# A recommender forward pass: one buffer set per batch tile, all gathers in one run, the pair work behind them

## The diff under test

`gathered`, `emb`, `pairs`, `z1` and the accumulator get one copy per tile. The gathers no longer wait for the interactions. During the gathers TensorE does the transposes and the field products; the interactions of all tiles, the moves, the pair products and the layers follow the last gather. The interactions of odd tiles use the two banks of the transposes. Layer 2 still runs in two parts, layers 3 and 4 once for the whole batch. The weight loads after the first wait each for a gathered group of tile 0.

```diff
-        gathered = sb("gathered", [P, NF, D])
+        gathered = sb("gathered", [P, TILES, NF, D])
...
-        emb = sb("emb", [P, P, PLACES])
-        pairs = sb("pairs", [P, SLOTS, P])
-        z1 = sb("z1", [P, H1])
+        emb = sb("emb", [P, B, PLACES])
+        pairs = sb("pairs", [P, TILES, SLOTS, P])
+        z1 = sb("z1", [P, TILES, H1])
...
-        acc = ps("acc", [P, H1])
         inter = [ps(f"inter{i}", [P, 512]) for i in range(2)]
-        bank_a, bank_b, bank_c = (ps(f"bank_{x}", [P, 512]) for x in "abc")
+        acc = [ps(f"acc{t}", [P, H1]) for t in range(TILES)]
...
+        def inter_banks(t):
+            return turned if t % 2 else inter
...
             for g in range(W_GROUPS):
+                if g:
+                    c0, c1 = GROUPS[g - 1]
+                    sp.wait_ge(group_in[0][g - 1], 2 * (c1 - c0) * 16)
                 groups = slice(g * W_GROUP, (g + 1) * W_GROUP)
                 sp.dma_start(w[:, groups, :], w1[:, groups, :]).then_inc(w_in[g], 16)
...
-                if t:
-                    pool.wait_ge(inter_done, 2 * t)
                 for g, (c0, c1) in enumerate(GROUPS):
...
             def interactions(t):
-                pe.wait_ge(dense_placed, t + 1)
-                kept(t, 2)
-                kept(t, 3)
+                if t == 0:
+                    pe.wait_ge(dense_placed, 1)
+                kept(LAST, 2)
+                kept(LAST, 3)
+                if t >= 2:
+                    moved(t - 2)
...
             for t in range(TILES):
                 turn(t, 0)
-                kept(t, 0)
-                field_products(t, 0)
-                turn(t, 1)
-                turn(t, 2)
-                kept(t, 1)
-                turn(t, 3)
-                interactions(t)
+                if t:
+                    field_products(t - 1, NG - 1)
                 for g in range(1, NG):
-                    field_products(t, g)
-                pair_product(t)
-                if t < LAST:
-                    z1_to_features(t, [(0, K1)], [bank_c])
-                if t == LAST - 1:
-                    layer2(early, LAST - 1, [[(m, k) for m in range(2) for k in range(K1)]], (bank_a, bank_b))
-                    layer3(early, 0, bank_c)
-                    layer4(early, 0, bank_a)
-            z1_to_features(LAST, Z1_STEPS, (bank_a, bank_b, bank_c))
-            layer2(late, LAST, LAYER2_STEPS, (bank_a, bank_b))
-            layer3(late, 1, turned[0])
-            layer4(late, 1, turned[1])
+                    turn(t, g)
+                    if t < LAST or g < NG - 1:
+                        field_products(t, g - 1)
+            interactions(0)
+            interactions(1)
+            field_products(LAST, NG - 2)
+            field_products(LAST, NG - 1)
+            pair_product(0)
+            interactions(2)
+            z1_to_features(0, at_once)
+            pair_product(1)
+            interactions(3)
+            z1_to_features(1, at_once)
+            pair_product(2)
+            z1_to_features(2, at_once)
+            pair_product(3)
+            layer2(early, 2, [[(m, k) for m in range(2) for k in range(K1)]], (acc[0], acc[1]))
+            z1_to_features(3, Z1_STEPS)
+            layer2(late, 3, LAYER2_STEPS, (acc[2], turned[1]))
+            layer3(whole, 1, inter[0])
+            layer4(whole, 0, inter[1])
```

More of the change, by code:

```diff
@@ L40 @@
 Z1_STEPS = [(0, 1), (1, 2), (2, 4)]
-STEPS = len(Z1_STEPS)
 K1 = H1 // P
@@ L103, in build @@
         turned = [ps(f"turned{i}", [P, 512]) for i in range(2)]
-        acc = ps("acc", [P, H1])
         inter = [ps(f"inter{i}", [P, 512]) for i in range(2)]
-        bank_a, bank_b, bank_c = (ps(f"bank_{x}", [P, 512]) for x in "abc")
-        dense_mm1, dense_mm2 = bank_a[0:D, :], bank_b[0:D, :]
+        acc = [ps(f"acc{t}", [P, H1]) for t in range(TILES)]
+        dense_mm1, dense_mm2 = inter[0][0:D, :], inter[1][0:D, :]
         idx_in = sem("idx_in")
@@ L121, in build @@
         ones_set = sem("ones_set")
-        group_in = [sem(f"group_in{g}") for g in range(NG)]
+        group_in = [[sem(f"group_in{t}_{g}") for g in range(NG)] for t in range(TILES)]
         group_turned = sem("group_turned")
@@ L143, in build, with tile_of, evens, odds @@
         block = ctx.enter_context(nc.Block())
-        def evens(g):
+        def tile_of(t):
+            return slice(t * P, (t + 1) * P)
+        def evens(t, g):
             c0, c1 = GROUPS[g]
-            return emb[:, :, EVEN_PLACE + c0:EVEN_PLACE + c1].rearrange("p b c -> p c b")
-        def odds(g):
+            return emb[:, tile_of(t), EVEN_PLACE + c0:EVEN_PLACE + c1].rearrange("p b c -> p c b")
+        def odds(t, g):
             c0, c1 = GROUPS[g]
             if g == 2:
-                return emb[0:D, :, 0:2 * SLOTS].rearrange("p b (h s) -> p h s b", s=SLOTS)[:, :, 4:6, :]
+                return emb[0:D, tile_of(t), 0:2 * SLOTS].rearrange("p b (h s) -> p h s b", s=SLOTS)[:, :, 4:6, :]
             first = ODD_PLACES[c0]
-            return emb[0:D, :, first:first + c1 - c0].rearrange("p b c -> p c b")
+            return emb[0:D, tile_of(t), first:first + c1 - c0].rearrange("p b c -> p c b")
         def turned_odds(g):
@@ L165, in turned_all, with move @@
             return turned[g % 2][:, 0:(c1 - c0) * P].rearrange("p (c b) -> p c b", b=P)
-        def move(copy, k, quads):
+        def inter_banks(t):
+            return turned if t % 2 else inter
+        def move(copy, t, k, quads):
             b0, b1 = BANK_FROM[k:k + 2]
+            bank = inter_banks(t)[k]
             for j in quads:
@@ L172, in move @@
                     top = QUAD_SLOTS[q]
-                    src = inter[k][QUAD * j:QUAD * j + PLACES, 0:(b1 - b0) // 4 * PLACES] \
+                    src = bank[QUAD * j:QUAD * j + PLACES, 0:(b1 - b0) // 4 * PLACES] \
                         .rearrange("p (n g) -> p n g", g=PLACES)[:, :, SLOTS * q:SLOTS * q + top]
-                    dst = pairs[QUAD * q:QUAD * q + PLACES, 0:top, b0:b1] \
+                    dst = pairs[QUAD * q:QUAD * q + PLACES, t, 0:top, b0:b1] \
                         .rearrange("p s (n j) -> p n s j", j=4)[:, :, :, j]
@@ L178, in move, with z1_bank @@
             return last
+        def z1_bank(t, step):
+            return (inter[0], inter[1], turned[0])[step] if t == LAST else acc[t]
         @block.sync
@@ L184, in _ @@
             for g in range(W_GROUPS):
+                if g:
+                    c0, c1 = GROUPS[g - 1]
+                    sp.wait_ge(group_in[0][g - 1], 2 * (c1 - c0) * 16)
                 groups = slice(g * W_GROUP, (g + 1) * W_GROUP)
                 sp.dma_start(w[:, groups, :], w1[:, groups, :]).then_inc(w_in[g], 16)
-            sp.wait_ge(y_done, 2)
+            sp.wait_ge(y_done, 1)
             sp.dma_start(out, y[:]).then_inc(y_out, 16)
@@ L204, in _ @@
                         pool.indirect_dma_start(
-                            out=gathered[:, s, :], out_offset=None, in_=tables,
+                            out=gathered[:, t, s, :], out_offset=None, in_=tables,
                             in_offset=bass.IndirectOffsetOnAxis(ap=rows[:, t, s:s + 1], axis=0),
-                        ).then_inc(group_in[g], 16)
+                        ).then_inc(group_in[t][g], 16)
         @block.tensor
@@ L221, in turn @@
                 c0, c1 = GROUPS[g]
-                pe.wait_ge(group_in[g], (t + 1) * 2 * (c1 - c0) * 16)
+                pe.wait_ge(group_in[t][g], 2 * (c1 - c0) * 16)
+                if g >= 2:
+                    kept(t, g - 2)
+                elif t:
+                    kept(t - 1, g + 2)
                 for c in range(c0, c1):
                     mm = nc.tensor.transpose(turned[g % 2][:, (c - c0) * P:(c - c0 + 1) * P],
-                                             gathered[:, 2 * c:2 * c + 2, :].rearrange("p f d -> p (f d)"), ident)
+                                             gathered[:, t, 2 * c:2 * c + 2, :].rearrange("p f d -> p (f d)"), ident)
                 mm.then_inc(group_turned, 1)
@@ L234, in field_products @@
                     pe.wait_ge(w_in[g], 16)
+                kept(t, g)
                 for c in range(*GROUPS[g]):
-                    nc.tensor.matmul(acc[:], emb[:, :, place(2 * c)], w[:, c, :], start=(c == 0), stop=False)
+                    nc.tensor.matmul(acc[t][:], emb[:, tile_of(t), place(2 * c)], w[:, c, :],
+                                     start=(c == 0), stop=False)
             def interactions(t):
-                pe.wait_ge(dense_placed, t + 1)
-                kept(t, 2)
-                kept(t, 3)
+                if t == 0:
[4 more added lines that the diff above has]
+                    moved(t - 2)
                 for k in range(2):
@@ L245, in interactions, with moved, z1_to_features @@
                         j, n = b % 4, (b - BANK_FROM[k]) // 4
-                        mm = nc.tensor.matmul(inter[k][QUAD * j:QUAD * j + PLACES, n * PLACES:(n + 1) * PLACES],
```

(111 more changed lines are left out.)

## The program it belongs to

```python
h = relu(dense @ dw1 + db1)
dense_emb = relu(h @ dw2 + db2)                    # 512 x 64
sparse_emb = emb_tables[f_ids, sparse_idx]         # 512 x 26 x 64
emb = concatenate([dense_emb[:, None, :], sparse_emb], axis=1)   # 512 x 27 x 64
inter = einsum('bfd,bgd->bfg', emb, emb)
pairs = inter[:, iu0, iu1]                         # the 351 products f < g
z = concatenate([emb.reshape(B, -1), pairs], axis=1)             # 512 x 2079
z = relu(z @ ow1 + ob1)                            # 512 wide
z = relu(z @ ow2 + ob2)                            # 256 wide
z = relu(z @ ow3 + ob3)                            # 128 wide
y = z @ ow4 + ob4
```

## Baseline

| | |
|---|---|
| median of three runs | 224.91 us |
| time of the profiled execution | 222.44 us |
| its span in the trace | 220.6 us |
| TensorE busy | 130.1 us (59%) |
| GpSimd busy | 98.7 us (45%), 104 gathers |
| VectorE / ScalarE busy | 41.4 / 49.1 us |
| mean granted TensorE clock | 0.791 of full speed |
| chain that ended last: an unknown queue, TensorE, issue, GpSimd | 32%, 27%, 15%, 11% |

### Its profile

The page is one execution under the profiler, slowest core; times in us unless marked ns, Lnnn a source line. Parts: engine busy times, 40 slices in busy tenths (PEclk is TensorE's granted clock), DMA queues, the critical chain, the costliest instruction groups (busy, mean ns, idle before and its releaser), DMA issues.

```text
span 220.6 us, 2964 instructions
## 1 busy us (share of the span) xinstructions
PE 130.1 (59%) x1300; PEld 71.4 (32%) x1300; DVE 41.4 (19%) x98; ACT 49.1 (22%) x101; POOL 98.7 (45%) x109
## 2 busy tenths in 40 slices
PE   3301732599919324799604717997912359349995
PEld 0001321456314113455302415553500125245544
DVE  3000030560010004630010057201000110463001
ACT  0501202560050003630103037201010130363011
POOL 3777774057777710377777301777775000000000
PEclk9999996569995855589975875799985557857999
DMA  6998432012333310023342200133333000000000
GB/s 190 363 339 305 31 27 20 3 14 25 26 28 27 25 13 3 12 27 26 27 29 23 19 0 6 24 25 27 26 26 26 0 0 0 3 3 3 0 0 0
DMA packets 4575, 9.79 MB, mean 44 GB/s; under 512 B 2065, under 2 KB 2065, under 8 KB 3922
## 3 DMA queue, kind: packets, MB, share of 16 engines
q0 software_dynamic: 3328, 3.41, 17.9%
q1 hardware_dynamic: 1010, 5.30, 6.0%
q10 hardware_dynamic: 224, 0.89, 1.3%
HBM read 9.59 MB, written 0.00 MB: 43 GB/s over the span
## 4 chain that ended last, share of the span: by engine, by line
another core or an unknown queue 32%; PE 27%; issue 15%; POOL 11%; DVE 10%; DMA 2%; ACT 2%
PE acc L236 11%; POOL gathered L204 11%; PE inter L246 6%; PE acc L257 5%; DVE pairs L177 4%; DVE emb L407 2%; DVE emb L406 2%; PE turned L224 1%; DMA gathered<-tables,rows 1%; DVE z1t L419 1%; DMA idx_raw<-idx 1%; PE bank_c L284 1%; PE bank_a L290 1%; ACT emb L333 0%
## 5 line engine op out<-in xcount | busy, mean ns | idle before, releaser
L204 POOL DMA_INDIRECT gathered<-tables,rows x104 | 98.3, 945 | 69.8 <-PE inter L246 36.8
L236 PE MATMUL acc<-w,emb 128*128 128x512 f32 x104 | 62.9, 769 | 18.4 <-issue 12.0
L236 PEld LDWEIGHTS acc<-w,emb 128*128 128x128 f32 x104 | 31.9, 314 | 45.1 <-issue 31.7
L224 PE MATMUL turned<-small,gathered 128*128 128x128 f32 x52 | 10.6, 334 | 34.7 <-DMA gathered<-tables,rows 22.9
L344 ACT ACTIVATE pairs<-inter 28x108 f32<-28x108 f32 (+3 forms) x64 | 22.7, 355 | 17.4 <-PE inter L246 16.7
L177 DVE COPY pairs<-inter 28x108 f32<-28x108 f32 (+3 forms) x64 | 22.6, 352 | 13.6 <-PE inter L246 12.8
L257 PE MATMUL acc<-w,pairs 128*128 128x512 f32 x56 | 24.7, 592 | 0.0
L332 ACT ACTIVATE emb<-turned 128x512 f32<-128x512 f32 x8 | 8.8, 1094 | 68.6 <-remote 36.0
L246 PE MATMUL inter<-emb 64*28 64x28 f32 x1024 | 13.7, 221 | 12.9 <-issue 9.0
L224 PEld LDWEIGHTS turned<-small,gathered 128*128 128x128 f32 x52 | 7.4, 167 | 41.1 <-issue 16.6
L406 DVE COPY emb<-turned 128x512 f32<-128x512 f32 (+1 forms) x8 | 5.9, 735 | 76.9 <-PE turned L224 41.0
(11 more groups left out here) (44 smaller groups left out, 32.8 us busy)
## 6 DMA issues: line engine op xcount, KB each, us to landing
w<-w SPq DMA_DIRECT2D x5, 1024.0 KB, 8.8
gathered<-tables,rows POOLq DMA_INDIRECT x104
small<-small_pack ACTq DMA_DIRECT2D x1, 706.5 KB, 5.8
dense_sb<-dense_pack ACTq DMA_DIRECT2D x1, 160.5 KB, 2.9
idx_raw<-idx SPq DMA_DIRECT2D x1, 39.0 KB
idx_raw<-idx SPq DMA_DIRECT2D x1, 13.0 KB, 1.9
out<-y SPq DMA_DIRECT2D x1, 2.0 KB
```

The costliest lines, as they stand in the source:

```text
L204: pool.indirect_dma_start(out=gathered[:, s, :], out_offset=None, in_=tables, in_offset=bass.IndirectOffsetOnAxis(ap=rows[:, t, s:s + 1], ...
L224: mm = nc.tensor.transpose(turned[g % 2][:, (c - c0) * P:(c - c0 + 1) * P], gathered[:, 2 * c:2 * c + 2, :].rearrange("p f d -> p (f d)"), ...
L236: nc.tensor.matmul(acc[:], emb[:, :, place(2 * c)], w[:, c, :], start=(c == 0), stop=False)
```

## On the chip

Slower: a run takes 11.0% more time than it did.

The change made the kernel slower: 249.18 us median (246.91 to 250.28) against 224.05 us (222.83 to 225.87) before, a ratio of 1.110, 95% interval 1.105 to 1.115. Every ratio is one of mean times and leaves out runs more than 1.5% above the fastest of their kernel (one of the kernel after here, three of the seven of the kernel before in the experiments), so it can differ a little from the ratio of the medians. The profiled execution took 249.78 us, its span is 248.0 us.

A forecast was written before the change was run, and what follows sets the result against it. Bound by GpSimd's unbroken gathers, then TensorE's work behind them: 137.2 us to the first interactions + 26 + 24.1 + 4.3 + 16.5 + 7 = 215, plus about 4 to measured time, given as 218.5 us; eight in ten 209 to 229.

The forecast's parts named there:

- The gathers: On GpSimd, without stops: one gather starts every 1.248 us, so the last starts at 132.3 us.
- The step that failed: TensorE under the gathers: transposes, copies and all but five of 52 field products fit; first interactions at 137.2 us.
- The tail: Work behind the last gather, paced by TensorE: interactions 26, pair products 24.1, field products 4.3, layers 16.5, clock 7 us.
- The four pair products: On TensorE behind the last gather: four products of 6.0 us each, 24.1 us.
- the layers: Behind the last pair product: 6.9 us from the trace plus about 9.5 estimated for moved or wider work, 16.5 us.
- The interactions: Four rounds on TensorE behind the last gather, 5.4 to 7.2 us each before, with stalls; taken as 26 us.
- The clock: The granted clock falls around interactions; three slow returns in the products after them cost 7 us.
- the five field products: Field products left over behind the last gather, on TensorE at 0.43 us per half: 4.3 us.
- The sum's last term: The step from the profiled span to the measured time: about 4 us on top of 215.
- The rival that was named: Interactions among pair products hold the clock low through the tail; 28.4 us of products double, 239 us; slower given 0.20.

## Afterwards

### Why the prediction was wrong

**The cause.** While GpSimd runs indexed gathers without a stop and TensorE has more than a little to do, TensorE's work counts as done at only about one instruction (a matmul or a weight load) per 1.4 us once a burst has been taken in. Its signals to ScalarE and VectorE then come up to 50.3 us late. Put into the old kernel alone, without any new order of work, the unbroken gathers took it from 223.25 to 290.3 us. With short stops put back into the gathers of the changed kernel (23.4 us in all), the largest delay fell from 50.3 to 3.6 us and the time from about 249 to 231.65 us. This is the main part of the loss: 17.5 of some 25 us. Plain loads in the gathers' place delayed no signal by more than 0.84 us. By what path the gathers hold TensorE up is not shown, nor whether they would without the recording of a trace, which every run here had.

**The gathers: right.** The prediction had the last gather start at 132.3 us, from a spacing of 1.248 us; it started at 132.53.

**The step that failed** is the sentence that transposes, copies and all but five of the 52 field products fit under the gathers, with the first interactions at 137.2 us. By busy time they do fit (in the trace after, 61.3 us of field products and 9.9 of transposes, against some 130 us of gathers); the step took for granted that TensorE runs beside the gathers at its own pace, and put the hold-up at nothing. When the last gather had landed, only 21 products were done. The last late copies of transposes came at 146.42 and 149.28 us, then the remaining products up to the fourth tile took their time, and the interactions started at 180.75 us, 43.6 later than forecast. The stretches of the changed kernel (stretch, us, then busy time with count for TensorE, weight loads, VectorE, ScalarE and GpSimd, granted clock, DMA share, GB/s):

```profile
36.00:135.90 99.90, 23.63 (x52) 12.56 (x50) 2.94 (x4) 4.37 (x4) 73.75 (x78) 0.66 0.37 47
135.90:180.75 44.85, 29.30 (x78) 18.48 (x79) 6.76 (x10) 11.08 (x10) 0.00 (x0) 0.80 0.00 0
180.75:248.00 67.25, 54.67 (x1144) 31.17 (x1144) 26.85 (x73) 26.64 (x73) 0.00 (x0) 0.90 0.01 2
```

In the 100 us under the gathers of tiles 1 to 3 TensorE did 52 matmuls, in the 45 us after them 78. VectorE and ScalarE worked 2.9 and 4.4 us in that first stretch, so neither was the limit.

**The tail: too dear rather than too cheap.** Forecast from the first interactions on: 77.9 us; measured: 67.25. The four pair products took the 24.1 us that were given to them, the layers 16.8 for 16.5. The interactions took 19.2 instead of 26 (12.0 for the first two rounds together, 4.9 and 2.3 for the others): the first two rounds had three stalls, 5.8 us in all, the two that follow a pair product only one, of 2.43. Why is not shown. The clock cost 2.9 us, all in the five field products (7.19 against 4.3), instead of 7. In all the tail came out 10.7 us below its forecast, which hid part of the miss by luck: the span came out 32.9 us over the 215 of the sum, not 43.6. The sum's last term was off as well: 215 and 4 are 219, not 218.5, and from span to measured time the profiled execution shows 1.8 us (248.0 to 249.78).

**The rival that was named did not come.** A clock held at its lower level through the tail was to give 239 us. The mean granted clock there was 0.90, and each pair product took the 6.0 us that it takes at the upper level.

**What else the new order cost.** With the stops back the kernel still took 231.65 us against 223.25. Its last gather starts 13.6 us earlier than before (154.65 against 168.22), but 24.3 us more work stand behind it (76.7 against 52.4), since the pair products and interactions of all four tiles are there. Part of the loss that is left can still be late signals, up to 3.6 us each. Whether that order gains anything with gathers that disturb nobody was not tried.

**What the profile of before had shown.** Its chain put 32% of the span to "another core or an unknown queue", on a kernel of one core. The prediction did not ask what that was. Part of it looks like the same effect, cut short by the stops. In the timeline of the kernel before:

```profile
72.76 0.60 PE L224 MATMUL turned<-small,gathered 128*128 128x128 f32 x4
...
82.43 1.08 DVE L406 COPY emb<-turned 128x512 f32<-128x512 f32 x1 [19.75 <-remote]
```

VectorE copied the second group of tile 1 at 82.43 us, 9.1 us after its transposes had ended at 73.36 and 5.3 after that tile's last gather had started at 77.17. It read a product of the second layer 13.4 us late, at 173.41, behind the last gather of all. In tile 0 no copy was later than 0.11 us. The rest of those stretches holds other work of TensorE. The wait of 36.8 us that the change took away also gave TensorE time to catch up.

A page bears on how this is read. The Trainium skill, "Perfetto Trace Analysis", section "Tensor Engine Instruction (MATMUL, LD_WEIGHTS)", says that the profile's end of a matmul is an estimate, and that the signal is sent only after PSUM has acknowledged the writes, outside the recorded window. The trace agrees that the signal can come well behind that end: to the waiting copy it was 0.04 us in quiet stretches and up to 50.3 us under the gathers. Whether it was the acknowledgement that came late, no run here shows.

### What to carry to other kernels

Do not count TensorE work as hidden under a long run of indexed gathers because its busy time fits: look for late starts of the engines that wait for it, and for "unknown queue" shares in the chain, before taking the gathers' stops away. Removing a wait that looks like pure loss can remove the pause in which another engine catches up; try that one part alone first (here it cost 67 us by itself). If the gathers must run on, give TensorE little to do under them: 26 instructions per 26 gathers came through unharmed here, 78 did not. Under plain loads in the gathers' place all 78 did.

### What the runs showed of the hardware that was not expected

- Under an unbroken run of indexed gathers TensorE, with 78 instructions or more to do per tile of 26 gathers, advanced at 1.40 us per instruction, in two ways of seeing it: one matmul with its weight load per 2.80 us in a row of small products that waited for no other engine, and 33.6 us for 24 instructions between two late signals. Without gathers the same small products needed some 0.01 us each (a round of 256 took 2.36 us behind the gathers of the changed kernel).
- The hold-up outlasts the gathers: the last one was issued at 132.53 us, and the next late copy came at 146.42.
- It is the indexed gather, not the traffic: 104 plain loads of the same size from GpSimd in 55 us, or from SyncE in 66, delayed no copy by over 0.84 us. The first late copy of the change came at 42.81, 39 us after the first gather, so the 55 us were long enough to show a delay. Those loads read neighbouring rows and took GpSimd 0.54 us each instead of 1.25, so whether the index itself, the scattered rows or what GpSimd does for them counts stays open.
- By what path the gathers hold TensorE up stays open as well. Every timed run listed here has a recorded span and clock, so no run shows the kernel without record-keeping.
- The Trainium skill, "NOTIFIC — the notification-queue block", section "7.1 Overflow: three behaviours, one of which stalls the engine", says that the block that writes the trace's records can hold up the engine that makes them. No run here shows whether it did, but records do get lost under the indexed gathers: of the 1664 landing signals of the gathers the trace of the changed kernel holds 276, that of the kernel before 511, those of both kernels with plain loads all 1664. The kernel with only the transposes under the gathers holds 269 and had no late copy, so records can go missing without a delay. Until a kernel is timed without recording, the hold-up may in part belong to the recording.
